# Attention weights quantised between the image blocks' statistics, and turned ahead of the last token columns

## The edit

SyncE loads the attention's weights ahead of blocks 8 to 15 of the images, and their biases behind them. VectorE quantises the weights ahead of block 8's statistics instead of behind the second token row; it also subtracts strip 1 ahead of the first two `affine`. It takes the last two token rows in two chains of four tokens instead of one of eight. TensorE turns both parts of the weights ahead of the last column (2) of "y2", instead of one there and one behind it, and turns the third row of tokens ahead of the second part of the queries and keys. ScalarE's instructions are put in the order that goes with it.

```diff
--- before.py
+++ after.py
@@ -374,14 +374,15 @@
             sp.dma_start(tok_b_row[:], tok_b).then_inc(sem("tok_b_in"), 16)
             blocks_in(4, 8)
             sp.dma_start(xs[:, 2], x_strips[:, 2]).then_inc(sem("x_in2"), 16)
-            blocks_in(8, 16)
-
             for tile, part, row, n in QKV_TILES:
                 sp.dma_start(wnat[part:part + n, tile, :], qkv_w[row:row + n, :]).then_inc(sem("wnat_in"), 16)
+            for c in range(2):
+                sp.dma_start(wnat[0:96, 5 + c, :], proj_w[96 * c:96 * c + 96, :]).then_inc(sem("wnat_in"), 16)
+            blocks_in(8, 16)
+
+            for tile, part, row, n in QKV_TILES:
                 col = 128 * tile + part
                 sp.dma_start(wT1[K1:K1 + 1, col:col + n], qkv_b[:, row:row + n]).then_inc(sem("bias_in"), 16)
-            for c in range(2):
-                sp.dma_start(wnat[0:96, 5 + c, :], proj_w[96 * c:96 * c + 96, :]).then_inc(sem("wnat_in"), 16)
             for c in range(2):
                 sp.dma_start(proj_b_col[:, c:c + 1], proj_b[:, 96 * c:96 * c + 96].rearrange("o a -> a o")).then_inc(sem("bias_in"), 16)
             sp.dma_start(b1_rows[:], ffn0_b[K1:K1 + 1, :].rearrange("o (a b) -> (o a) b", b=128)).then_inc(sem("bias_in"), 16)
@@ -588,14 +589,14 @@
                         act.activation(of_row(x[rws], i), ps[rws, TURN_AT[i] + off, :].rearrange("p (j b) -> p b j", j=4),
                                        ACT.Copy).then_inc(sem(f"xT{off}_ready"), 1)
 
+            act.wait_ge(sem("wfq_int"), 1)
+            for t in range(5):
+                ins = act.activation(wnat[:, t, :], wnat[:, t, :], ACT.Copy, scale=stat[:, 80 + t:81 + t])
+            ins.then_inc(sem("wfq_ready"), 1)
             first_norms(0)
             first_norms(1)
             turned(0)
             turned(1)
-            act.wait_ge(sem("wfq_int"), 1)
-            for t in range(5):
-                ins = act.activation(wnat[:, t, :], wnat[:, t, :], ACT.Copy, scale=stat[:, 80 + t:81 + t])
-            ins.then_inc(sem("wfq_ready"), 1)
             act.wait_ge(sem("wT_ps"), 1)
             act.activation(wT0[:, 0:512], ps[:, 6, :], ACT.Copy)
             act.activation(wT0[:, 512:576], ps[:, 7, 0:64], ACT.Copy)
@@ -640,15 +641,15 @@
                     ins = act.activation(dst[:, 4 * g:4 * g + 4, :].rearrange("p t (r c) -> p t r c", r=3), src[:, odd], ACT.Copy, scale=mask)
                 ins.then_inc(sem("s_act"), 1)
 
+            first_norms(2)
             for mt in range(3):
                 queries(0, mt)
-            first_norms(2)
             first_norms(3)
+            turned(2)
             queries(1, 0)
-            turned(2)
+            queries(1, 1)
             turned(3)
-            for mt in (1, 2):
-                queries(1, mt)
+            queries(1, 2)
             for g in (2, 3):
                 for mt in QK_PARTS[g]:
                     queries(g, mt)
@@ -936,12 +937,12 @@
                         pe.wait_ge(sem("xT1_ready"), 2)
                         pe.wait_ge(sem("wfq_ready"), 1)
                         turned_weights(0, slice(0, 128))
+                        pe.wait_ge(sem("m2_out"), 1)
+                        turned_weights(1, slice(128, DIM)).then_inc(sem("wT_ps"), 1)
                     for c, j in columns(b):
                         w = w_row[:, 3 * (b + 1) + c, :] if P == 2 else w_of(P, b, c)
                         mm = part(name, j, strip, slice(0, 128), w, b, c)
                 mm.then_inc(sem("tok_ps"), 1)
-            pe.wait_ge(sem("m2_out"), 1)
-            turned_weights(1, slice(128, DIM)).then_inc(sem("wT_ps"), 1)
             pe.wait_ge(sem("wT_ready"), 1)
             pe.wait_ge(sem("bias_in"), 16 * BIASES)
             pe.wait_ge(sem("ones_row"), 1)
@@ -958,7 +959,6 @@
                 for at, mt in enumerate(QK_PARTS[g]):
                     n = 3 * g + at
                     if n == 5:
-                        transposes(2)
                         transposes(3)
                     if n >= 4:
                         qk_free(n - 4)
@@ -996,6 +996,7 @@
                 mm.then_inc(sem("s_ps"), 1)
 
             qk(0)
+            transposes(2)
             qk(1)
             qk(2)
             qk(3)
@@ -1328,7 +1329,49 @@
                 dve.wait_ge(sem("wg_added"), n + 1)
             dve.wait_ge(sem("wg_scaled"), len(TRIPLES))
             dve.tensor_tensor(w_row, wg[:, 0:12, :], wg[:, 12:24, :], ALU.add).then_inc(sem("w_row"), 1)
+            wmx, wmn, wsc, wiv = (stat[:, 64 + 8 * n:71 + 8 * n] for n in range(4))
+
+            def attention_weights():
+
+                dve.tensor_reduce(wmx, wnat[:], AX.X, ALU.max)
+                link(dve.tensor_reduce(wmn, wnat[:], AX.X, ALU.min, negate=True))
+                link(dve.tensor_tensor(wsc, wmx, wmn, ALU.max))
+                wabs, whi, wer, wlo = wmx, wmn, stat[:, 232:239], stat[:, 224:231]
+                link(dve.tensor_copy(wabs, wsc))
+                link(dve.tensor_scalar(wsc, wsc, 1 / 127.5, None, ALU.mult))
+
+                def scale_error():
+
+                    link(dve.tensor_scalar(whi.bitcast(U32), wsc.bitcast(U32), 0xFFFFF000, None, ALU.bitwise_and))
+                    dve.tensor_tensor(wlo, wsc, whi, ALU.subtract)
+                    link(dve.scalar_tensor_tensor(wer, whi, 127.5, wabs, ALU.mult, ALU.subtract))
+                    link(dve.scalar_tensor_tensor(wer, wlo, 127.5, wer, ALU.mult, ALU.add))
+
+                scale_error()
+                link(dve.scalar_tensor_tensor(wsc, wer, -1 / 127.5, wsc, ALU.mult, ALU.add))
+                scale_error()
+
+                link(dve.scalar_tensor_tensor(wlo, wabs, 2.0 ** -18 / 127.5, wer, ALU.mult, ALU.is_ge))
+                link(dve.tensor_scalar(wlo, wlo, 127.0, None, ALU.add))
+                link(dve.tensor_scalar(wsc, wsc, FQ_EPS, None, ALU.max))
+                link(dve.reciprocal(wiv, wsc))
+                def each(ap):
+                    return ap.unsqueeze(2).to_broadcast([128, 7, DIM])
+
+                w = wnat[:]
+                link(dve.tensor_tensor(w, w, each(wiv), ALU.mult))
+                link(dve.scalar_tensor_tensor(w, w, -127.4999, w, ALU.is_le, ALU.subtract))
+                link(dve.tensor_scalar(w, w, ROUND, ROUND, ALU.add, ALU.subtract))
+                for t in range(7):
+                    ins = dve.tensor_scalar(w[:, t, :], w[:, t, :], wlo[:, t:t + 1], -127.0, ALU.min, ALU.max)
+                link(ins)
+                dve.tensor_scalar(stat[:, 80:85], wsc[:, 0:5], -1.0, None, ALU.mult).then_inc(sem("wfq_int"), 1)
+
             for m in range(16):
+                if m == 8:
+                    dve.wait_ge(sem("wnat_set"), 1)
+                    dve.wait_ge(sem("wnat_in"), 128)
+                    attention_weights()
                 dve.wait_ge(sem(f"blk_in{m % 4}"), 16 * (m // 4 + 1))
                 for c in range(4):
                     ins = dve.bn_stats(grid[:, 4 * m + c].rearrange("p a b -> p (a b)"), blkbuf[:, m % 4, c, :])
@@ -1365,44 +1408,6 @@
             link(dve.scalar_tensor_tensor(ve, second, LN_EPS, a, ALU.add, ALU.subtract))
             rsqrt(y, ve, a, b)
             link(dve.tensor_tensor(ny, off, y, ALU.mult))
-            wmx, wmn, wsc, wiv = (stat[:, 64 + 8 * n:71 + 8 * n] for n in range(4))
-
-            def attention_weights():
...
             def projection_rows():
 
                 w = wnat[0:96, 5:7, :]
@@ -1443,16 +1448,13 @@
             link(dve.tensor_tensor(group, above[:, 0:8], above[:, 1:9], ALU.subtract))
             link(dve.tensor_tensor(stat[:, 216:220], group[:, 0:4], group[:, 4:8], ALU.add))
             link(dve.tensor_scalar(stat[:, 216:220], stat[:, 216:220], HD ** -0.5, None, ALU.mult))
+            less(0, 1)
             dve.wait_ge(sem("tok_bc_ready"), 1)
             affine(0)
             affine(3)
-            less(0, 1)
             token_row(0)
             less(1, 3)
             token_row(1)
-            dve.wait_ge(sem("wnat_set"), 1)
-            dve.wait_ge(sem("wnat_in"), 128)
-            attention_weights()
             affine(1)
             affine(2)
             dve.wait_ge(sem("tok_ps"), 3)
@@ -1462,7 +1464,8 @@
                     ins = dve.scalar_tensor_tensor(h[:, t, :], sum_ps("m2", j), y[:, t:t + 1], h[:, t, :], ALU.mult, ALU.add)
             ins.then_inc(sem("m2_out"), 1)
             dve.wait_ge(sem("m2_out"), 1)
-            token_row(2, 2)
+            token_row(2)
+            token_row(3)
 
             def keys(g, mt):
                 n, i = 3 * g + QK_PARTS[g].index(mt), QK_ROWS[g]
```

More of the change, by code:

```diff
@@ L376, in _ @@
             sp.dma_start(xs[:, 2], x_strips[:, 2]).then_inc(sem("x_in2"), 16)
+            for tile, part, row, n in QKV_TILES:
+                sp.dma_start(wnat[part:part + n, tile, :], qkv_w[row:row + n, :]).then_inc(sem("wnat_in"), 16)
+            for c in range(2):
+                sp.dma_start(wnat[0:96, 5 + c, :], proj_w[96 * c:96 * c + 96, :]).then_inc(sem("wnat_in"), 16)
             blocks_in(8, 16)
```

(33 more changed lines are left out.)

## The computation

```python
def _fq_weight_int8(w):                     # of the attention's qkv and proj weights
    qmin, qmax = (-128.0, 127.0)
    mn = w.min(axis=1, keepdims=True)
    mx = w.max(axis=1, keepdims=True)
    scale = jnp.maximum(jnp.maximum(-mn, mx) / ((qmax - qmin) / 2.0), EPS)
    return jnp.clip(jnp.round(w / scale), qmin, qmax) * scale

# x: [128, 3, 64, 64]
# _L0_tok_ref: the image and four copies of it shifted by 8 pixels, cut into 16x16 patches
mu = patches.mean(axis=-1, keepdims=True)
var = patches.var(axis=-1, keepdims=True)
xn = (patches - mu) * jax.lax.rsqrt(var + LN_EPS) * ln_gamma + ln_beta
h = jnp.einsum('bnp,dp->bnd', xn, W) + b   # 128 images x 16 tokens x 192

# _L0_attn_ref(_layernorm(h)): 12 heads
qkv = x2 @ _fq_weight_int8(w_qkv).T + b_qkv
attn = jnp.einsum('bhnd,bhmd->bhnm', q, k) * scale
...

h = h + _L0_attn_ref(_layernorm(h, axis=-1), ...)
h = h + _L0_ffn_ref(_layernorm(h, axis=-1), ...)    # one of 4 experts for each token
h = h + _L1_attn_ref(_layernorm(h, axis=-1), ...)   # linear attention
h = h + _L1_ffn_ref(_layernorm(h, axis=-1), ...)    # 2 of 8 experts for each token
```

## The kernel as it stood

| | before |
|---|---|
| time, median of 3 runs (lowest to highest) | 601.36 us (598.15 to 602.83) |
| time of the profiled execution | 599.71 us |
| span of the profiled execution | 597.9 us |
| mean granted TensorE clock | 0.914 of full speed |
| TensorE matmul, busy | 490.4 us (82%) |
| VectorE, busy | 320.5 us (54%) |
| ScalarE, busy | 205.2 us (34%) |
| GpSimd, busy | 154.5 us (26%) |

### One profiled run, no edit

How to read it: one execution, slowest core, us unless ns; L and a number is a source line. 1 busy time by engine, 2 the same in 40 slices (tenths; PEclk the granted TensorE clock), 3 DMA queues, 4 the chain that set the end, 5 groups by cost and what they waited for, 6 DMA issues and landing times.

```text
span 597.9 us, 12484 instructions
## 1 busy us (share of the span) xinstructions
PE 490.4 (82%) x4400; PEld 454.5 (76%) x4401; DVE 320.5 (54%) x1041; ACT 205.2 (34%) x440; POOL 154.5 (26%) x148
## 2 busy tenths in 40 slices
PE   4999999977523586899999299669999999999950
PEld 4999996566522386799998286658999999999950
DVE  1568999788999897222221366783222222222207
ACT  4630014856993256233334052161111121211110
POOL 1592000000001000565534100006444434443220
PEclk9999999999557787999999699779999999999995
DMA  8995000000007322587779900023666556667026
GB/s 313 408 338 154 31 1 1 1 3 1 0 1 246 100 107 106 152 229 188 175 229 325 304 15 0 1 107 93 198 196 191 170 165 190 193 177 204 20 76 267
DMA packets 39939, 84.86 MB, mean 142 GB/s; under 512 B 7190, under 2 KB 22850, under 8 KB 38866
## 3 DMA queue, kind: packets, MB, share of 16 engines
q1 hardware_dynamic: 32498, 72.81, 37.3%
q0 software_dynamic: 7392, 11.41, 8.3%
HBM read 70.33 MB, written 13.86 MB: 141 GB/s over the span
## 4 chain that ended last, share of the span: by engine, by line
PE 70%; DVE 16%; DMA 6%; ACT 4%; issue 2%; POOL 0%; SPq 0%; DVEq 0%; ACTq 0%; POOLq 0%
PE ps L1125 18%; PE ps L879 14%; PE ps L1101 13%; PE ps L1109 6%; DMA made<-xT,to_i 3%; PE ps L819 2%; DVE h L1910 2%; PE ps L994 1%; PE ps L1092 1%; PE ps L966 1%; DVE xT L1757 1%; PE ps L967 1%; PE ps L860 1%; PE ps L859 1%; DVE arena L1613 1%
## 5 line engine op out<-in xcount | busy, mean ns | idle before, releaser
L1125 PE MATMUL ps<-arena,xn 128*128 x696 | 123.1, 327 | 2.1 <-ACT xn L769 2.1
L1125 PEld LDWEIGHTS ps<-arena,xn 128*128 128x128 f32 x696 | 111.8, 190 | 4.2 <-issue 3.9
L508 POOL DMA_INDIRECT xT<-rows,from_i x58 | 56.3, 970 | 166.3 <-DVE from_i L1771 123.1
L523 POOL DMA_INDIRECT made<-xT,to_i x58 | 67.9, 1170 | 100.0 <-DVE xT L1809 65.7
L879 PE MATMUL ps<-arena 128*128 128x192 f32 (+1 forms) x588 | 85.7, 336 | 8.8 <-ACT arena L549 8.8
L879 PEld LDWEIGHTS ps<-arena 128*128 128x128 f32 (+1 forms) x588 | 84.1, 197 | 9.0 <-ACT arena L549 8.4
L1101 PE MATMUL ps<-xn,arena 128*128 128x128 f32 x696 | 86.7, 275 | 0.0
L1101 PEld LDWEIGHTS ps<-xn,arena 128*128 128x128 f32 x696 | 84.8, 192 | 0.0
L772 ACT ACTIVATE xn<-ps 128x384 f32<-128x384 f32 x78 | 32.6, 493 | 141.3 <-PE ps L1111 115.0
L1797 DVE COPY xn<-ps 128x128 f32<-128x128 f32 x58 | 16.9, 291 | 115.3 <-PE ps L1093 111.7
L769 ACT ACTIVATE xn<-ps,b_all 128x128 f32<-128x128 f32 x114 | 30.8, 389 | 60.6 <-PE ps L1111 49.0
(11 more groups left out here) (372 smaller groups left out, 757.4 us busy)
## 6 DMA issues: line engine op xcount, KB each, us to landing
arena<-ffn_a SPq DMA_DIRECT2D x58, 384.0 KB, 3.9
arena<-ffn_b SPq DMA_DIRECT2D x116, 96.0 KB, 4.2
arena<-x_blocks SPq DMA_DIRECT2D x16, 384.0 KB, 7.1
arena<-x_strips SPq DMA_DIRECT2D x3, 1536.0 KB, 12.2
arena<-ffn SPq DMA_DIRECT2D x4, 1152.0 KB, 12.2
rows<-xn SPq DMA_DIRECT2D x8, 384.0 KB, 2.3
arena<-made SPq DMA_DIRECT2D x4, 768.0 KB, 6.7
arena<-tok_w SPq DMA_DIRECT2D x8, 288.0 KB, 7.4
```

Of the source, the lines that this page charges most:

```text
L508: pool.indirect_dma_start(sx[:, k % 6], None, F["src"], bass.IndirectOffsetOnAxis(from_i[:, k:k + 1], 0)).then_inc(sem(f"sx_in{k % 6}"), 16)
L523: pool.indirect_dma_start(F["made"], bass.IndirectOffsetOnAxis(to_i[:, k:k + 1], 0), yo[:, k % 3], None, compute_op=(ALU.add, ALU.bypass)[ ...
L1125: mm = pe.matmul(ps[:, result_bank(k, N), 0:DIM], hT[:, u % 2, 128 * c:128 * c + 128], F["w2"][:, bass.ds(e2 + DIM * c, DIM)], start=(c == ...
```

## A guess before measuring

TensorE was taken to bound this part, with VectorE nearly full beside it. A new 2.3 us wait less the 1.4 us gap gave +0.9 us, so 602.2 us, range 598.0 to 606.5.

## Timing with the edit

The edit cost 1.7% of the run time.

| | before | after |
|---|---|---|
| time, median of 10 runs (lowest to highest) | 602.74 us (598.15 to 605.23) | 612.41 us (610.24 to 615.46) |
| time of the profiled execution | 599.71 us | 611.39 us |
| span of the profiled execution | 597.9 us | 609.6 us |
| TensorE matmul, busy | 490.4 us | 495.8 us |
| VectorE, busy | 320.5 us | 326.2 us |

The ratio of the times is 1.0172, 95% interval 1.0144 to 1.02: slower, by about 10 us, and outside the range of 598.0 to 606.5 us.

The account below looks back on a forecast made before the run.

Parts of the forecast that it names:

- The early turn of the weights takes the gap of 1.4 us away: Behind the last token columns: weights turned earlier, so ScalarE's four copies run under 18 matmuls and TensorE's 1.4 us gap goes.
- Splitting the chain of the last two token rows gains nothing: Last two token rows: their chains gave TensorE no wait before; splitting costs VectorE about 3 us more of small steps.
- From the first subtraction on VectorE runs 27 us without slack to the sums that release the second weight turn: VectorE after the first strip subtraction: 27 us without slack, its sums ready about when TensorE arrives for the second weight turn.
- The early loads cost some tenths, mostly covered: Loading the weights first and refilling the four block buffers late: costs some tenths of a us, mostly covered.
- The quantisation takes 12.0 us: VectorE ahead of block 8: quantisation keeps its earlier 12.0 us, putting the end of the statistics at 68.1 us.
- TensorE stands 2.3 us: After strip 2: TensorE needs the first half of the subtraction at 67.5 us, VectorE has it at 69.8.
- the 5 us that it names: Time the first half of the first strip subtraction had to spare before TensorE needed it, before the change.
- The sum ends there: Total of +2.3 - 1.4 = +0.9 us; nothing behind the key copies changes, so the end moves by about that.
- way to slower: Late loads, GpSimd slowing the quantisation, later hand-overs making TensorE wait 6 us or more, clock falling: 608 us; slower chance 0.09.

## Looking back

### Why the prediction was wrong

The prediction was 602.2 us, within 1% of the time before; the kernel takes 612.41 us where it took 602.74. The main cause of the loss is one wait. VectorE's quantisation of the attention's weights stands ahead of half of the block statistics and so of the subtraction of strip 2 from strip 1, which TensorE needs when it has done strip 2 of the images. TensorE stood there for 8.09 us where it had not stood at all, and started again at half the clock. With the quantisation left out (the weights go through unrounded) and all else as changed, TensorE waited nowhere in the stretch and the kernel took 600.67 us, a ratio of 0.9995 (0.9956 to 1.0034). With only the loads and the quantisation moved, the wait was 7.95 us and the ratio 1.0148 (1.0082 to 1.0214).

Step by step, by the start of the first query product, which went from 99.51 to 108.41 us:

- *The early turn of the weights takes the gap of 1.4 us away.* Right. Without the quantisation the first query product starts at 98.09 us.
- *Splitting the chain of the last two token rows gains nothing.* As far as the runs show, right: no run changed it alone, but from the first query product to the scores it took 24.3 to 24.5 us with the chains split and 24.6 with one chain, the third row's turn where it was and the quantisation moved.
- *From the first subtraction on VectorE runs 27 us without slack to the sums that release the second weight turn.* Right: 74.11 to 101.33 us, and TensorE, late by its wait, did not stand there.
- *The early loads cost some tenths, mostly covered.* Wrong. The quantisation starts at 40.38 us, and block 8 had started at 38.25: 2.1 us. The 32 statistics of blocks 8 to 15 then take 10.4 us instead of 9.5, since the last blocks could not be loaded before the quantisation had ended and buffers came free. Together 3.0 us. The loads alone, without a quantisation, made the first subtraction 2.1 us late (58.96 us for 56.85).
- *The quantisation takes 12.0 us.* Wrong in its new place: 15.0 us. The 12.0 was read between 79 and 91 us, where GpSimd is idle. At 43 us GpSimd is adding up scaled patch weights, and small steps of VectorE ended just when one of its sums ended: 0.91 and 1.26 us, and four more of 0.44 to 0.56, instead of 0.17. With these sums cut to one column of 192 the quantisation took 12.0 us there. The Trainium skill, on the page "SBUF — State Buffer", section "Who interferes with whom", says that a VectorE instruction with two inputs in SBUF contends with a GpSimd instruction that reads SBUF, and that `tensor_reduce` never does on trn2. This trace agrees on both: the tensor-tensor step was held, the reduction over 1344 elements beside GpSimd's work took 1.55 us against 1.54 alone. Two steps with one input, a product and a mask with constants, were held as well, 0.44 and 0.45 us instead of 0.17.
- *TensorE stands 2.3 us.* Mis-sized for the two reasons above. The subtraction came 3.0 + 3.0 us later than forecast, its first half ready at 75.88 us instead of 69.8. 2.3 + 6.0 us, less the 0.4 us that TensorE itself came later, is 7.9 of the 8.1 us of wait. What VectorE had to spare was in the forecast's sum: 56.07 + 1.7 = 57.8 us against the 67.5 at which TensorE needs the first half are 9.7 us, since the subtraction moves ahead of the two `affine` (the 5 us that it names are those of the old order). All beyond them is paid in full.
- *The sum ends there.* It left out the clock. At the granted clock of 0.50 and 0.61 around 76 us, against 1.00 in the same stretch before, 102 matmuls took 18.35 us instead of 16.7. The prediction named the clock only in its way to slower, together with late loads and GpSimd's sums, which are the three terms that came; one part of that way did not, waits at every later hand-over.

The terms as measured: 0.4 us that TensorE came later to the end of strip 2 (67.9 for 67.5), 8.1 of wait, 1.6 of clock, less 1.4 of gap, make 8.7 of the 8.9 us. The scores start 8.6 us later (132.69 for 124.06). The medians differ by 9.7 us, and the spans of the two profiled executions by 11.7, so 3.1 us of these come behind the start of the scores. From there to the end the profiled executions took 473.8 us before, 476.9 after, and from 474.5 to 480.1 in the experiments that were compared in several runs, though nothing was changed there. These times go with the clock. Of the changed kernel's 3.1 us, 1.8 arise between 73 and 97 us behind the start of the scores (granted clock 0.61 where it was 0.69 before, from 75 to 90 us behind it) and the rest from 201 us on. In the 15 us that begin 210 us behind that start the windows read (the last three figures are the granted clock, the DMA share and GB/s), before, after, and in the two experiments with the longest ends (478.1 us with the quantisation alone put back, 480.1 with it behind the first subtraction):

```profile
334.06:349.06 15.00, 9.23 (x64) 8.37 (x65) 6.02 (x37) 4.42 (x8) 0.00 (x0) 0.76 0.70 216
342.69:357.69 15.00, 7.20 (x44) 6.16 (x45) 5.22 (x18) 2.60 (x5) 0.00 (x0) 0.68 0.87 251
339.40:354.40 15.00, 7.29 (x36) 6.61 (x37) 5.39 (x17) 1.23 (x3) 0.00 (x0) 0.54 0.82 233
339.48:354.48 15.00, 7.28 (x33) 6.55 (x34) 4.53 (x15) 1.07 (x2) 0.00 (x0) 0.50 0.82 222
```

The granted clock there was 0.76, 0.68, 0.54 and 0.50, and 0.72 to 0.77 in the four other profiled executions, whose ends took 473.6 to 475.2 us. Why it stays low for longer in some executions, and whether the change has a part in it, no run shows.

Putting the quantisation back alone does not bring the old time back: 607.71 us, and 603.58 with its loads put back too, each against a time before of 602.96 and 601.02. The early turn then waits for VectorE's sums of the middle token rows, 2.65 and 1.54 us, and the slow clock behind it costs another 3.1 and 1.7 us. So both halves of the change lose by themselves (ratios 1.0148 and, for the turns and chains without the moved quantisation and loads, 1.0045, 95% interval 1.0015 to 1.0075): the turn needs VectorE to be early, and the new place of the quantisation makes VectorE late. Behind the first subtraction the quantisation took 12.0 us, and TensorE waited 4.02 us for the second subtraction instead: 608.33 us.

### What to carry to other kernels

Work moved forward on an engine delays everything that it is put ahead of, so what counts is the slack of the first thing that another engine needs from it: here 9.7 us of slack stood against 15.0 us of work and 3.0 us of late loads. The duration of a step is read where it will stand, beside what the other engines and queues do there, not where it stood. A wait of TensorE in a dense stretch is priced with the slow matmuls behind it, which can cost as much as the wait.

### What the runs showed of the hardware

- Short waits of TensorE can halve its granted clock too, and the price did not grow with the wait. Waits of 1.54, 2.65, 4.02, 4.27, 7.95 and 8.09 us were followed by 1.7, 3.1, 2.6, 2.9, 1.6 and 1.6 us of slower matmuls (measured against 0.164 us for one, and for the short runs against 3.19 us for 18 and 0.78 for five turns). Each is from one profiled execution. In the longest wait the clock had fallen some 3.7 us before TensorE started again (0.92 over the 5.3 us to 73.20 is 0.85 us at half, and all of the 2.8 us behind), so part of the slow stretch passed unused. Behind the wait of 1.54 us the clock fell only some 1.4 us after TensorE had started again.
- The length of a wait does not by itself decide it. The waits of 1.38 us ahead of the first query product, in the kernel before and with the loads and the quantisation alone moved, left the clock at 1.00. All eight kernels wait 1.89 or 1.90 us ahead of the scores: six kept 1.00 over the next 8 us; the changed kernel (0.59 from 134.69 to 137.69 us) and the one without the quantisation (0.50 from 122.54 to 124.54) did not.
- A step of VectorE on seven numbers for each partition, 0.17 us by itself, takes up to 1.26 us when a GpSimd addition of 128x576 elements runs beside it; not every such step is held (0.17 us at 45.05 and 47.10). The block statistics of the changed kernel were not slowed: 4.26 us for 16 of them with GpSimd's products and sums beside them at 30 us, and 4.25 at 55 us without.
